# Eight quads of dots to a PSUM bank, and the third tile's top layers over steps 5 to 13 of the last tile

## What was changed

A group is eight quads in place of four. The 27 columns of each quad stand side by side in the bank (stride 27), where before each quad had a stretch of 128 columns. A tile so has four groups in place of eight and each engine makes half as many copies, each of 32 x 216 elements in place of 32 x 108. The number and size of matmuls stay. The plans change with the groups, and in the last tile the four chunks of `top0` and the first half of `top1` move from steps 5, 6, 6, 7 and 9 to steps 5, 7, 9, 11 and 13. The last tile's own dots ahead of its last step go from three groups of four quads (steps 14, 15, 16) to two groups of eight (steps 14, 15).

```diff
-    GROUP = 4
+    GROUP = 8
     GROUPS = QUADS // GROUP
-    SIDE = 32
-    PACK = SIDE // SLOTS
...
     def whole_plan(t):
         u = t - 1
-        plan = {1: (("dots", u, 0),), 2: (("dots", u, 1), ("dots", u, 2)), 3: (("dots", u, 3),),
-                4: (("dots", u, 4), ("dots", u, 5)), 5: (("dots", u, 6), ("dots", u, 7)),
-                8: (("top0", u, 0), ("top0", u, 1)),
+        plan = {1: (("dots", u, 0),), 2: (("dots", u, 1),), 3: (("dots", u, 2),), 4: (("dots", u, 3),),
+                7: (("top0", u, 0),), 8: (("top0", u, 1),),
                 9: (("top0", u, 2),), 10: (("top0", u, 3),), 11: (("top1", u, 0), ("top1", u, 1)),
                 12: (("logit", u, 0),)}
...
     def last_plan(t):
         u = t - 1
-        return {0: (("dots", u, 1), ("dots", u, 2)), 1: (("dots", u, 3), ("dots", u, 4)),
-                2: (("dots", u, 5), ("dots", u, 6)), 3: (("dots", u, 7),),
-                5: (("top0", u, 0),), 6: (("top0", u, 1), ("top0", u, 2)), 7: (("top0", u, 3),),
-                9: (("top1", u, 0),), 14: (("dots", t, 0),), 15: (("dots", t, 1),), 16: (("dots", t, 2),)}
+        return {0: (("dots", u, 1),), 1: (("dots", u, 2),), 2: (("dots", u, 3),),
+                5: (("top0", u, 0),), 7: (("top0", u, 1),), 9: (("top0", u, 2),), 11: (("top0", u, 3),),
+                13: (("top1", u, 0),), 14: (("dots", t, 0),), 15: (("dots", t, 1),)}
...
-    OWN = 3
+    OWN = 2
...
-        ps_g = [pb(f"ps_g{i}", [P, GROUP, P]) for i in range(BANKS)]
+        ps_g = [pb(f"ps_g{i}", [P, 512]) for i in range(BANKS)]
...
         def dots_block(t, group, g):
 
-            col = FEATS * (g % PACK)
-            src = ps_g[(GROUPS * t + group) % BANKS][SLOTS * g:SLOTS * g + SLOTS, :, col:col + FEATS]
+            src = ps_g[(GROUPS * t + group) % BANKS][SLOTS * g:SLOTS * g + SLOTS, 0:GROUP * FEATS]
             q0 = QUADS * g + GROUP * group
-            return dots[:, :, q0:q0 + GROUP], src.rearrange("n q m -> n m q")
+            return dots[:, :, q0:q0 + GROUP], src.rearrange("n (q m) -> n m q", q=GROUP)
...
                 for q in range(GROUP):
                     pos = QUAD * (GROUP * group + q)
-                    for side in range(P // SIDE):
-                        some = buf[:, pos + PACK * side:pos + PACK * side + PACK, :]
+                    for g in range(QUAD):
+                        one = buf[:, pos + g, :]
                         last = nc.tensor.matmul(
-                            ps_g[bank % BANKS][SIDE * side:SIDE * side + SIDE, q, 0:PACK * FEATS],
-                            some.rearrange("p g n -> p (g n)"), some[:, :, 0:FEATS], start=True, stop=True)
+                            ps_g[bank % BANKS][SLOTS * g:SLOTS * g + SLOTS, FEATS * q:FEATS * q + FEATS],
+                            one, one[:, 0:FEATS], start=True, stop=True)
                 last.then_inc(dots_done, 1)
```

More of the change, by code:

```diff
@@ L483, in _ @@
                 dve.wait_ge(num_transposed, c + 1)
-                nc.vector.tensor_copy(numT[:, c, :], ps_g[c][:].rearrange("p q b -> p (q b)")).then_inc(num_placed, 1)
+                nc.vector.tensor_copy(numT[:, c, :], ps_g[c][:]).then_inc(num_placed, 1)
             nc.vector.memset(wt0[:], 0.0).then_inc(wt0_zeroed, 1)
@@ L704, in _ @@
                 for t in range(TILES):
-                    last = nc.tensor.transpose(ps_g[c][:, t, :], num[:, t, P * c:P * c + P], ident[:])
+                    last = nc.tensor.transpose(ps_g[c][:, P * t:P * t + P], num[:, t, P * c:P * c + P], ident[:])
                 last.then_inc(num_transposed, 1)
```

## What the kernel has to compute

```python
x = num                                            # 512 x 256
for w, b in bot:                                   # 256 -> 512 -> 256 -> 128
    x = leaky(x @ w + b)                           # leaky: max(x, 0.01 x)
emb = vmap(lambda t, i: t[i])(tables, cat)         # 26 tables of 25000 x 64: one row of each per sample
sp = einsum('fbe,fep->fbp', emb, proj_w) + proj_b  # 64 -> 128 for each of 26 features
feats = concatenate([x[None], sp]).transpose(1, 0, 2)   # 512 x 27 x 128
dots = einsum('bne,bme->bnm', feats, feats)        # 27 x 27 dot products per sample
out = concatenate([dots[:, upper triangle], num])  # 351 + 256
for w, b in top[:-1]:                              # 607 -> 512 -> 256
    out = leaky(out @ w + b)
out = sigmoid(out @ w_last + b_last)               # -> 1
```

## Where the time went without the edit

| what | before |
|---|---|
| time, median of 3 runs | 161.66 us (159.44 to 162.15) |
| time of the profiled execution | 161.28 us |
| its span | 159.0 us |
| mean granted TensorE clock | 0.828 |
| TensorE matmuls busy | 124.3 us (78%) |
| GpSimd busy | 102.4 us (64%) |
| VectorE busy | 62.7 us (39%) |
| ScalarE busy | 43.9 us (28%) |
| copies of dots on VectorE (L521) | 64, 16.5 us |
| copies of dots on ScalarE (L404) | 64, 15.5 us |
| TensorE, dots (L651) | 1024, 16.1 us |

### One profiled run, no edit

One profiled execution on the slowest core, in us unless ns is written; L12 is line 12 of the kernel. 1 busy time (PEld: TensorE's weight loads), 2 busy tenths in 40 slices (PEclk: granted clock), 3 DMA queues, 4 the chain that ended last, 5 costly groups with the idle time before them and its releaser, 6 DMA issues.

```text
span 159.0 us, 3990 instructions
## 1 busy us (share of the span) xinstructions
PE 124.3 (78%) x1578; PEld 96.9 (61%) x1578; DVE 62.7 (39%) x169; ACT 43.9 (28%) x149; POOL 102.4 (64%) x112
## 2 busy tenths in 40 slices
PE   0589799769967563998477948996777999997883
PEld 0434355345546352998366738884666997887872
DVE  1572453233236442135143631355452163445031
ACT  3003412232345340012223420126341013435002
POOL 5677777777777777777777777777777777200000
PEclk9999999999999985589955585999755599755599
DMA  4995655344673246323233343323335312101300
GB/s 133 266 230 108 163 69 70 52 44 49 83 155 28 31 33 87 26 30 26 27 26 31 30 67 47 28 28 34 28 26 82 39 27 26 23 0 17 49 4 1
DMA packets 11546, 9.23 MB, mean 58 GB/s; under 512 B 3263, under 2 KB 9000, under 8 KB 11528
## 3 DMA queue, kind: packets, MB, share of 16 engines
q0 software_dynamic: 3328, 3.41, 24.1%
q1 hardware_dynamic: 7399, 4.51, 13.7%
q10 hardware_dynamic: 800, 1.05, 1.9%
HBM read 7.98 MB, written 0.00 MB: 50 GB/s over the span
## 4 chain that ended last, share of the span: by engine, by line
PE 43%; POOL 22%; DMA 19%; issue 9%; DVE 4%; ACT 2%; ACTq 0%
POOL emb L353 22%; PE ps_h L632 16%; DMA emb<-in_L_rec_tables_dram,index 15%; PE ps_h L672 6%; PE ps_p L611 6%; PE ps_t L599 5%; PE ps_p L616 4%; PE ps_h L685 3%; DMA num<-in_r_num_dram 3%; DVE dots L521 2%; DMA inter<-dots 1%; PE ps_g L651 1%; PE ps_g L705 1%; ACT bot_pre L376 1%; DVE numT L484 1%
## 5 line engine op out<-in xcount | busy, mean ns | idle before, releaser
L353 POOL DMA_INDIRECT emb<-in_L_rec_tables_dram,index x94 | 90.7, 965 | 29.9 <-issue 25.3
L508 DVE TENSOR_TENSOR feats<-ps_p,cols 128x256 f32<-128x256 f32 (+1 forms) x57 | 26.8, 474 | 57.8 <-PE ps_p L611 53.2
L611 PE MATMUL ps_p<-embT,wp 128*128 128x128 f32 x188 | 35.6, 324 | 0.1
L599 PE MATMUL ps_t<-ident,emb 128*128 128x128 f32 x47 | 16.5, 351 | 22.6 <-DMA emb<-in_L_rec_tables_dram,index 19.1
L611 PEld LDWEIGHTS ps_p<-embT,wp 128*128 128x128 f32 x188 | 31.3, 236 | 3.1 <-issue 2.6
L395 ACT COPY embT<-ps_t 128x128 f32<-128x128 f32 (+1 forms) x57 | 15.0, 264 | 48.7 <-PE ps_t L599 48.4
L599 PEld LDWEIGHTS ps_t<-ident,emb 128*128 128x128 f32 x47 | 7.3, 156 | 29.7 <-DMA emb<-in_L_rec_tables_dram,index 23.3
L672 PE MATMUL ps_h<-inter,wt 128*128 128x128 f32 (+1 forms) x128 | 21.7, 337 | 1.4 <-DMA inter<-dots 1.4
L672 PEld LDWEIGHTS ps_h<-inter,wt 128*128 128x128 f32 (+1 forms) x128 | 20.9, 254 | 1.7 <-DMA inter<-dots 1.7
L404 ACT COPY dots<-ps_g 32x108 f32<-32x108 f32 x64 | 15.5, 243 | 17.8 <-PE ps_g L651 16.6
L521 DVE COPY dots<-ps_g 32x108 f32<-32x108 f32 x64 | 16.5, 258 | 4.9 <-PE ps_g L651 3.2
(11 more groups left out here) (41 smaller groups left out, 66.8 us busy)
## 6 DMA issues: line engine op xcount, KB each, us to landing
emb<-in_L_rec_tables_dram,index POOLq DMA_INDIRECT x94, 3.4
wp<-in_L_rec_proj_w_dram SPq DMA_DIRECT2D x2, 416.0 KB, 6.2
num<-in_r_num_dram ACTq DMA_DIRECT2D x1, 512.0 KB, 4.1
wb<-in_L_rec_bot_w_dram ACTq DMA_DIRECT2D x1, 512.0 KB, 5.1
wb<-in_L_rec_bot_w_dram SPq DMA_DIRECT2D x1, 512.0 KB, 7.8
wt0n<-in_L_rec_top_w_dram SPq DMA_DIRECT2D x1, 512.0 KB, 4.3
wt<-in_L_rec_top_w_dram SPq DMA_DIRECT2D x1, 512.0 KB, 5.6
inter<-dots SPq DMA_DIRECT2D x8, 64.0 KB, 2.6
```

The costliest lines, as they stand in the source:

```text
L353: nc.gpsimd.indirect_dma_start(emb[:, f, :], None, table_rows, bass.IndirectOffsetOnAxis(ap=index[:, t, f:f + 1].bitcast(u32), axis=0),).t ...
L508: nc.vector.tensor_tensor(by_sample(t)[:, :, qs, 2 * j + 1:2 * j + 3], ps_p[k % 2][:, :, 0:QUAD * count].rearrange("p f (g q) -> p g q f", ...
L599: nc.tensor.transpose(ps_t[0:rows_k, :], src, ident[:]).then_inc(emb_transposed, 1)
L611: last = nc.tensor.matmul(ps_p[k % 2][:, f, :], wp[:, 2 * j + f, :], embT[:, k % 2, :], start=True, stop=True)
```

## On the chip

The kernel now needs 1.0% less time.

The changed kernel takes 159.36 us (median of 20 runs, 157.40 to 164.11), the kernel before 161.32 us (median of 20, 159.44 to 162.86). The ratio is 0.9898 with a 95% interval of 0.9865 to 0.9931: 1.0% faster, or 1.65 us. (The ratios here leave out the runs that lie over 1.5% above the fastest of their kernel; medians and ranges are of all runs.) The profiled execution took 157.96 us with a span of 156.2 us and a mean granted clock of 0.902, where before it was 159.0 us and 0.828. So the spans of this pair of traces differ by 2.8 us, more than the two kernels do: the profiled execution of the changed kernel is 1.4 us under its own median.

What follows compares the result with a forecast made beforehand. The prediction took the last tile to be bound first by GpSimd's gathers, then by TensorE. Its terms +0.8, +0.5 and -0.8 summed to +0.5 us, so 162.2 us, range 159.9 to 165.0.

Steps and rivals of the forecast that it cites:

- The first three tiles follow the gathers and keep their time: First three tiles: paced by GpSimd gathers, one every 1.25 us, which the change leaves alone; no time change, saved copies off the path.
- An empty step 6 costs 0.8 us of TensorE: Last tile, step 6 without a top layer: TensorE idles about 0.8 us awaiting step 7's second gather; +0.8 us.
- Four more quads ahead of the last projection cost 0.5 us: Last tile: two groups of eight replace three of four, adding one fifth of twenty quads' 2.55 us; +0.5 us.
- The row of copies is 0.8 us shorter: After the last dots begin: 2.0 us of dots plus two copies of 0.38 us, 2.8 in place of 3.6; -0.8 us.
- The clock may rise later, or fall later: TensorE's clock in the last tile: rising after 128 us gives about 165.3 us, falling after 138 us about 159.5.
- The two sides: TensorE's clock rising later, kernel about 165.3 us, against falling later, about 159.5 us; neither entered the sum.
- The side with the clock falling later: TensorE's clock falls later than 138 us, so the last projections keep full clock; kernel about 159.5 us.
- The sum of +0.5 us: Whole kernel: +0.8 for idling in step 6, +0.5 for four more quads, -0.8 for fewer last copies; 162.2 us.

## Afterwards

### Why the prediction was wrong

The changed kernel was forecast at 162.2 us, slower than the kernel before, and took 159.36, 1.0% faster. The main cause, by the traces, is TensorE's granted clock behind the last gathers, for which the forecast had no term. Before, the clock falls to its lower level at 136.9 us, ahead of the last projections; after the change it falls at 141.6, behind them, and is back at full when the top layer starts. In the profiled pair of traces, whose spans differ by 2.8 us, this gives 1.8: 0.56 us in the last projections and 1.25 in the 28 matmul instructions of the first top layer (3.50 in place of 4.75 us). The second cause is the shorter row of copies behind the last step: VectorE made ten copies of 32 x 108 elements, 0.29 us apart, and now makes four of 32 x 216, two of them behind the last bank. Its last copy, which lets the relay to `inter` start, ends 2.65 us after the last dots begin in place of 3.60, so 0.95 us earlier. Against both stand 0.9 us of rests in the last tile.

The gain needs both parts of the change. With the groups of eight kept and the top layers put back to their old steps, the row was as short (2.78 us), but the clock fell at 136.2 us, the top layer took 6.32 us, and the kernel was 0.8% slower than before (ratio 1.0083, 1.0015 to 1.0150). With only the copies behind the last step cut back into halves, the ratio went from 0.9898 to 0.9979 (0.9920 to 1.0039); the row was 0.5 us longer there, and in the trace the top layer was 2.6 us longer too, at the low clock. With the spread of the top layers alone the ratio was 0.9973 (0.9882 to 1.0064), which does not tell a gain from none.

The spread is what moves the fall of the clock, as far as one trace of each kernel can tell. The stretch at the full clock that begins between 123 and 131 us lasted 10.2 us in the four traces with the top layers at their old steps (the kernel before, that kernel with half of the first top layer left out, that kernel with sixteen quads ahead of the last step, and the groups of eight alone) and ended at 134.6 to 136.9 us. In five with them spread (the changed kernel, the spread alone, and the changed kernel with its copies cut in three ways) it lasted 13.7 to 17.1 us and ended at 141.5 to 147.3. In two more with them spread, where matmuls were left out of the first top layer or added in the rests, it lasted 6.8 us and ended at 130.2 and 132.1, so the spread by itself does not ensure it. How the measured 1.65 us divide is not shown either, as the pair of traces differs by more than the kernels do. The mean granted clock of an execution does not tell it: at 0.878 to 0.883 the changed kernel took 158.85 to 159.75 us and the kernel before 159.87 to 162.16. Why the clock falls where it does stays open.

Point by point:

- The first three tiles follow the gathers and keep their time: in keeping with the traces. The last gather starts at 134.68 us after the change and at 135.29 before, and such executions differ by up to 0.95 us there.
- An empty step 6 costs 0.8 us of TensorE, as the work held back is done later: right. The rest came, 0.89 us ahead of step 7, and a second of 0.34 us ahead of step 13. From step 6 to step 14 the changed kernel needs 11.79 us, the kernel before 10.86 and the groups of eight with the top layers at their old steps 10.72. That step 17 starts at the same time in both traces (139.38 and 139.43 us) does not show that the rest was free: the gathers ran 0.6 us earlier, and steps 16 and 17 had the full clock in place of the low one.
- Four more quads ahead of the last projection cost 0.5 us: right for work at the low clock. At the full clock, which the changed kernel has there, a group of four quads takes 0.46 us in the kernel before (0.65 at the low one), and from step 14 to step 16 the changed kernel is 0.40 us slower.
- The row of copies is 0.8 us shorter: right, with 0.82 at the low clock as before (the groups of eight alone) and 0.95 in the changed kernel. The eight-quad copy was put at 0.38 us and takes 0.37.
- The clock may rise later, or fall later, and cost or give some us: this is the step that failed. The two sides were held even, so the sum had no term for the clock. In the traces it fell 4.7 us later, and the last eight projection instructions went from 1.90 to 1.05 us, the top layer from 4.75 to 3.50. The side with the clock falling later was priced at 159.5 us, for last projections that keep the full clock. That the time came out at 159.36 is partly luck: in the profiled pair the larger part was in the top layer, which this side did not name, and its price lay below the stated range of 159.9 to 165.0 us.
- The sum of +0.5 us was added to a median of three runs, 161.66 us; the median of twenty is 161.32. So 0.3 of the 2.8 us by which the forecast was too high is the base.

The Trainium skill, on the page "TensorE: Matmul & The Clock Gate", section "What's actually happening", states that the slow clock is the default and that activity releases it. The rises agree: in the changed kernel the clock rises at 124.5 us after TensorE had been busy for nearly all of 120.6 to 124.5. The falls do not: in the kernel with groups of eight and the top layers at their old steps TensorE was busy for 4.00 of 4.00 us in each window of 4 us from 124 to 140, and its granted clock fell from 1.00 to 0.53 within that stretch, at 136.2 us. Here the measurement decides: on this kernel dense work did not hold the clock up.

### What to carry to other kernels

Count the small copies that follow the last matmul of a phase: with 0.15 us of each being the same for 54, 108 or 216 elements, laying twice as much in one PSUM bank shortens the row in front of the next transfer. Look for them in the chain of waits and not in the busy time: VectorE was busy with such copies for 16.5 us, and a row of 2.9 us of them stood in the chain. Where a step starts at the same time in two traces, compare the steps ahead of it at equal work before calling a cost absorbed: here a rest of 0.9 us was hidden by earlier gathers and a higher clock. And where two levels of TensorE's clock alternate, read durations of one form of matmul in each stretch first: a 1% change can be hidden or turned round by which work the low stretch meets, so undo each part in several runs before believing a pair of traces.

### What the runs showed of the hardware that was not expected

- Less TensorE work made a kernel slower. With 16 matmul instructions of the first top layer left out in each of the last two tiles, the changed kernel took 165.14 us, 2.8% over the kernel before. Its clock was low from 130.2 to 157.5 us.
- The same 28 matmul instructions behind the relay took from 3.50 us (3.51, 4.75, 5.04, 6.14 and 6.28) to 6.32 us in the profiled executions of different kernels, at the two levels of the clock and mixes of them. This spread of 2.8 us is larger than the whole difference between the kernels.
- VectorE's copy from PSUM took 0.20 to 0.21 us for 54 elements, 0.258 for 108 and 0.372 for 216: about 1.05 ns an element (0.114 us for 108 more) on top of 0.15 us.
- The changed kernel's 20 runs had mean granted clocks from 0.849 to 0.913 and times from 157.40 to 164.11 us. The mean does not order them: the lowest, 0.849, went with 160.50 us and 0.863 with 164.11.
